# A four-layer graph network: the order of ScalarE's copies in the L3 edge pass, and VectorE's products and scores in the L2 messages

### What is the reference?

```python
# L2, per edge (ms, mv: 64 scalars and 32 three-vectors, source row + destination row)
h = silu(_ln(edge_scalars @ rw1 + rb1, rg1, rbe1)); h = silu(_ln(h @ rw2 + rb2, rg2, rbe2))
w1, w2, w3, w4, w5 = split(h @ rw3 + roff)             # 64, 64, 32, 32, 32
o0a = w1 * ms;  o0b = w4 * (dot(mv, Y1) / SQ3)
o1a = (w2 * ms)[:, :, None] * Y1;  o1b = w3 * mv;  o1c = w5 * cross(mv, Y1) / SQ2
ls, lv = _eq_lin(concat(o0a, o0b), concat(o1a, o1b, o1c), lin_ws, lin_bs, lin_wv)
alpha, vs = ls[:, :64], ls[:, 64:]
a = einsum(_smooth_leaky(alpha), alpha_dot)            # 0.6 x + 0.4 x tanh(x / 2), 8 heads
# ... softmax of a over the edges of a node, weighted sum of vs and lv

# L3, per edge (xs, xv: the destination's row)
w0, w1, w2, w3, w4 = split(relu(edge_feature @ W_fc1) @ W_fc2)
out0a = w0 * xs;  out0b = w3 * dot(xv, sh1) / SQRT3
out1a = (w1 * xs)[:, :, None] * sh1;  out1b = w2 * xv;  out1c = w4 * cross(xv, sh1) / SQRT2
agg = segment_sum(concat(...), src)
```

### What does the change do?

L3: `spread(g, 1)` moves ahead of the copies and evacuations in ACT's group. L2: the columns of the message rows and of the weights are laid out anew, so that two DVE products become one of 160 columns; ACT makes a second copy of the 64 scalar columns for it (`double`), with two new semaphores. In `finish` the factor 0.4 goes into `dots` once, and one operation computes (tanh + 1.5) * dots where two did. The first two operations of `finish` move ahead of `norm`. The tables' columns are ordered on the host to match.

```diff
@@ pair_pass, ACT
                     spread(g, 0)
                     if more:
                         hidden(g + 1, nb)
+                    spread(g, 1)
+                    if more:
                         copies(g + 1, nb)
                     evacuate(g, 0)
                     evacuate(g, 1)
-                    spread(g, 1)
                     evacuate(g, 2)
                     evacuate(g, 3)
@@ message_phase, tiles and set-up
-        m = [sb(f"m{b}", [P, TG, FEAT + 4 * NV]) for b in range(2)]
+        m = [sb(f"m{b}", [P, TG, R_]) for b in range(2)]
...
-        per = 2 * (13 + 7 + 5)
+        per = 2 * (13 + 7 + 4)
+        MS, MD = 6 * NV, 6 * NV + 2 * NS
...
+                nc.vector.tensor_scalar(dots[:, :], dots[:, :], 0.4, None, ALU.mult).then_inc(s["centred"], 1)
@@ geometry, DVE
-                    done = c.mark(nc.vector.tensor_tensor(m[b][:, :, 0:FEAT], Gs[b][:, :, :], Gd[b][:, :, :], ALU.add))
-                    v = m[b][:, :, NS:FEAT]
+                    done = c.mark(nc.vector.tensor_tensor(m[b][:, :, 3 * NV:6 * NV + NS], Gs[b][:, :, :], Gd[b][:, :, :], ALU.add))
+                    v = m[b][:, :, 3 * NV:6 * NV]
...
                     done()
+                    dve.sem_inc(s["m_added"], 1)
@@ product, DVE
+                    dve.wait_ge(s["m_doubled"], i * 2 + b + 1)
                     w = WB[q]
                     yield
-                    nc.vector.tensor_tensor(R[q][:, 192:320].rearrange("p (m c) -> p m c", c=NS), w[:, 0:2 * NS].rearrange("p (m c) -> p m c", c=NS),
-                                            m[b][:, t, 0:NS].unsqueeze(1).to_broadcast([P, 2, NS]), ALU.mult)
+                    nc.vector.tensor_tensor(R[q][:, MS:R_], w[:, 0:2 * NS + NV], m[b][:, t, MS:R_], ALU.mult)
                     yield
-                    nc.vector.tensor_tensor(R[q][:, 320:352], w[:, 128:160], m[b][:, t, FEAT + 3 * NV:FEAT + 4 * NV], ALU.mult)
-                    yield
...
@@ finish, DVE
-                    done = c.mark(nc.vector.tensor_scalar(th[b][:, :, :], th[b][:, :, :], 0.4, 0.6, ALU.mult, ALU.add))
+                    done = c.mark(nc.vector.scalar_tensor_tensor(th[b][:, :, :], th[b][:, :, :], 1.5, dots[:, :].unsqueeze(1).to_broadcast([P, TG, H]), ALU.add, ALU.mult))
                     yield
                     turned_u = c.mark(...)
-                    yield
-                    done()
-                    done = c.mark(nc.vector.tensor_tensor(th[b][:, :, :], th[b][:, :, :], dots[:, :].unsqueeze(1).to_broadcast([P, TG, H]), ALU.mult))
@@ step, DVE
                     between = product(i, b, 2)
+                    rest = None
+                    if k is not None:
+                        rest = finish(c, *((k, 0) if b else (k, 1)))
+                        next(rest)
+                        next(rest)
                     if following:
                         norm(c, i * 2 + b + 2, following, after, between)
                     whole(between)
-                    if k is not None:
-                        whole(finish(c, *((k, 0) if b else (k, 1))))
+                    if rest is not None:
+                        whole(rest)
                     whole(product(i, b, 3))
@@ message_phase, ACT
+                def double(i, b):
+                    act.wait_ge(s["m_added"], i * 2 + b + 1)
+                    nc.scalar.activation(m[b][:, :, MS + NS:MD], m[b][:, :, MS:MS + NS], ACT.Copy).then_inc(s["m_doubled"], 1)
...
                     results(i, b, 2)
+                    if following:
+                        double(*following)
                     results(i, b, 3)
```

More of the change, by code:

```diff
@@ L1291, in message_phase @@
     H = 64
-    names = ["w_loaded", "centred", "in_free0", "in_free1", "in_loaded0", "in_loaded1", "at_loaded0", "at_loaded1", "h_ready", "square_ready",
+    names = ["w_loaded", "centred", "in_free0", "in_free1", "in_loaded0", "in_loaded1", "at_loaded0", "at_loaded1", "h_ready", "square_ready", "m_added", "m_doubled",
              "norm_ready", "tr_ready", "hid_done", "w_ready", "dve_step", "r_ready", "rt_ready", "rt_copied", "u_ready",
@@ L1468, in geometry @@
                     done()
-                    done = c.mark(nc.vector.tensor_tensor(m[b][:, :, FEAT + 3 * NV:FEAT + 4 * NV], t3[:, :, 0:NV], t1[:, :, 2 * NV:3 * NV], ALU.add))
+                    done = c.mark(nc.vector.tensor_tensor(m[b][:, :, MD:MD + NV], t3[:, :, 0:NV], t1[:, :, 2 * NV:3 * NV], ALU.add))
                     yield
@@ L1476, in geometry @@
                     done()
-                    c.link(nc.vector.tensor_tensor(m[b][:, :, FEAT:FEAT + 3 * NV], t1[:, :, :], t2[:, :, :], ALU.subtract))
+                    c.link(nc.vector.tensor_tensor(m[b][:, :, 0:3 * NV], t1[:, :, :], t2[:, :, :], ALU.subtract))
                     dve.sem_inc(in_free[b], 1)
@@ L1489, in product @@
                     dve.wait_ge(s["rt_ready"], tile(i, b, max(t - 1, 0)))
+                    dve.wait_ge(s["m_doubled"], i * 2 + b + 1)
                     w = WB[q]
                     yield
-                    nc.vector.tensor_tensor(R[q][:, 192:320].rearrange("p (m c) -> p m c", c=NS), w[:, 0:2 * NS].rearrange("p (m c) -> p m c", c=NS),
-                                            m[b][:, t, 0:NS].unsqueeze(1).to_broadcast([P, 2, NS]), ALU.mult)
+                    nc.vector.tensor_tensor(R[q][:, MS:R_], w[:, 0:2 * NS + NV], m[b][:, t, MS:R_], ALU.mult)
                     yield
-                    nc.vector.tensor_tensor(R[q][:, 320:352], w[:, 128:160], m[b][:, t, FEAT + 3 * NV:FEAT + 4 * NV], ALU.mult)
-                    yield
-                    nc.vector.tensor_tensor(R[q][:, 0:192].rearrange("p (k m c) -> p m k c", m=2, c=NV), w[:, 160:224].rearrange("p (m c) -> p m c", c=NV).unsqueeze(2).to_broadcast([P, 2, 3, NV]),
-                                            m[b][:, t, NS:FEAT + 3 * NV].rearrange("p (m k c) -> p m k c", m=2, c=NV), ALU.mult).then_inc(s["r_ready"], 1)
+                    nc.vector.tensor_tensor(R[q][:, 0:MS].rearrange("p (k m c) -> p m k c", m=2, c=NV), w[:, 160:224].rearrange("p (m c) -> p m c", c=NV).unsqueeze(2).to_broadcast([P, 2, 3, NV]),
+                                            m[b][:, t, 0:MS].rearrange("p (m k c) -> p m k c", m=2, c=NV), ALU.mult).then_inc(s["r_ready"], 1)
                 def finish(c, i, b):
@@ L1537, in step @@
                         whole(geometry(c, *following, tile(i, b, 0)))
+                dve.wait_ge(s["centred"], 12)
                 head = Chain(dve, s["dve_step"])
@@ L1620, in _ @@
                 square(0, None, (0, 0))
+                double(0, 0)
                 hidden(0, 0, 0)
@@ L1701, in _ @@
                 pe.wait_ge(s["w_loaded"], 16 * loads)
-                pe.wait_ge(s["centred"], 11)
+                pe.wait_ge(s["centred"], 12)
                 pe.wait_ge(s["ones_ready"], 8)
@@ L2432, in layout @@
     q = {k[7:]: v for k, v in n.items() if k.startswith("L2_gnn_")}
-    a["L2_pre"] = np.concatenate([pre_weights(q["msrc_ws"], q["msrc_wv"]), pre_weights(q["mdst_ws"], q["mdst_wv"])], 1)
+    halves = [pre_weights(q["msrc_ws"], q["msrc_wv"]), pre_weights(q["mdst_ws"], q["mdst_wv"])]
+    a["L2_pre"] = np.concatenate([part for w in halves for part in (w[:, NS:], w[:, :NS])], 1)
     a["L2_pre_scale"] = half_scales(1.0, 1.0)
     a["L2_pre_b"] = np.zeros((1, 2 * FEAT), np.float32)
-    a["L2_pre_b"][0, FEAT:FEAT + NS] = q["mdst_bs"]
+    a["L2_pre_b"][0, FEAT + 3 * NV:2 * FEAT] = q["mdst_bs"]
     def norm_rows(w0, b0, w1):
@@ L2444, in layout @@
     r3 = np.concatenate([q["rw3"], q["roff"][None]])
-    a["L2_rw3"] = np.concatenate([r3[:, 64:128], r3[:, 0:64], r3[:, 160:192], r3[:, 128:160], r3[:, 192:224]], 1)
+    a["L2_rw3"] = np.concatenate([r3[:, 64:128], r3[:, 0:64], r3[:, 160:192], r3[:, 192:224], r3[:, 128:160]], 1)
     def bias_first(w):
@@ L2456, in layout @@
         first, column = 64 * k, 32 * k
-        lin[first:first + NV, column:column + NV] = q["lin_wv"][NS:NS + NV]
-        lin[first + NV:first + 2 * NV, column:column + NV] = q["lin_wv"][NS + NV:]
-        sc[first + NV:first + 2 * NV] = 2 ** -0.5
+        lin[first:first + NV, column:column + NV] = q["lin_wv"][NS + NV:]
+        lin[first + NV:first + 2 * NV, column:column + NV] = q["lin_wv"][NS:NS + NV]
+        sc[first:first + NV] = 2 ** -0.5
     lin[192:256, 96:128] = q["lin_wv"][0:NS]
```

### What does the profiler show before the change?

The page is one execution under the profiler, slowest core; times in us unless marked ns, Lnnn a source line. Parts: engine busy times, 40 slices in busy tenths (PEclk is TensorE's granted clock), DMA queues, the critical chain, the costliest instruction groups (busy, mean ns, idle before and its releaser), DMA issues. The chain is left out here.

```text
span 9862.9 us, 201982 instructions
## 1 busy us (share of the span) xinstructions
PE 6408.0 (65%) x43513; PEld 4479.4 (45%) x43514; DVE 6475.1 (66%) x18341; ACT 3235.4 (33%) x10775; POOL 5169.6 (52%) x4618
## 2 busy tenths in 40 slices
PE   5676654677752477777777777113355688888884
PEld 2444432555542266666666666100022344455443
DVE  4777753566653488888888888145533577777775
ACT  1000001100000155555555555000011366666663
POOL 2777762777763156656555565000030377777772
PEclk6888875766665588888888888555555799999997
DMA  2555552444447133333333333235533499999996
GB/s 65 152 152 152 153 152 80 111 116 116 115 112 88 37 83 83 84 83 84 83 83 83 83 84 81 46 99 158 158 44 119 96 150 149 149 148 155 148 149 156
DMA packets 1146394, 1095.31 MB, mean 111 GB/s; under 512 B 289281, under 2 KB 1033308, under 8 KB 1145958
## 3 DMA queue, kind: packets, MB, share of 16 engines
q0 software_dynamic: 306480, 560.26, 29.4%
q1 hardware_dynamic: 587382, 410.08, 15.0%
q10 hardware_dynamic: 252480, 124.41, 4.7%
HBM read 627.94 MB, written 469.43 MB: 111 GB/s over the span
## 5 line engine op out<-in xcount | busy, mean ns | idle before, releaser
L922 POOL DMA_INDIRECT agg<-L3p_msg,L3p_idx x832 | 1392.3, 1673 | 579.7 <-ACT L3p_msg L1043 398.0
L1403 POOL DMA_INDIRECT msg_Gs<-table_s,msg_mi x808 | 816.5, 1010 | 1133.3 <-DMA msg_y<-direction 947.1
L551 POOL DMA_INDIRECT L0u_G<-table_short,L0u_mi x912 | 899.8, 987 | 424.3 <-issue 243.1
L551 POOL DMA_INDIRECT L1u_G<-table_short,L1u_mi x912 | 892.9, 979 | 433.3 <-issue 256.0
L1404 POOL DMA_INDIRECT msg_Gd<-table_d,msg_mi x808 | 839.7, 1039 | 273.5 <-issue 273.5
L1096 PE MATMUL psum<-L3p_prod,L3p_S 128*128 128x480 f32 x1664 | 796.4, 603 | 213.1 <-ACT L3p_prod L1036 182.6
L1679 PE MATMUL psum<-msg_wl,msg_RT 128*128 128x128 f32 (+1 forms) x4848 | 874.3, 329 | 57.9 <-ACT msg_RT L1580 53.0
L1679 PEld LDWEIGHTS psum<-msg_wl,msg_RT 128*128 128x128 f32 (+1 forms) x4848 | 809.7, 242 | 122.3 <-ACT msg_RT L1580 93.0
L1036 ACT ACTIVATE L3p_prod<-L3p_prod,pair_y 128x64 f32<-128x64 f32 x2496 | 635.9, 336 | 1.7 <-DVE L3p_prod L950 1.7
L1654 PE MATMUL psum<-ident,msg_xn 128*128 128x128 f32 x808 | 235.2, 389 | 583.7 <-DVE msg_xn L1439 580.7
L1043 ACT ACTIVATE L3p_msg<-psum 128x480 f32<-128x480 f32 x832 | 474.3, 570 | 383.1 <-PE psum L1096 230.2
(11 more groups left out here) (487 smaller groups left out, 16709.3 us busy)
## 6 DMA issues: line engine op xcount, KB each, us to landing
partial<-L0u_acc SPq DMA_DIRECT2D x228, 320.0 KB
values<-msg_V ACTq DMA_DIRECT2D x202, 320.0 KB
L3p_row<-rows SPq DMA_DIRECT2D x832, 64.0 KB
partial_count<-L1u_acc SPq DMA_DIRECT2D x228, 226.0 KB
att_V<-values ACTq DMA_DIRECT2D x456, 80.0 KB, 2.3
att_V<-values SPq DMA_DIRECT2D x456, 80.0 KB, 2.4
L3p_at<-in_tile SPq DMA_DIRECT2D x832, 32.0 KB
msg_at<-in_attr SPq DMA_DIRECT2D x202, 130.0 KB
```

The source lines that it names most:

```text
L551: pool.indirect_dma_start(G[m][:, j, :], None, table, bass.IndirectOffsetOnAxis(mi[m][:, j:j + 1], 0)).then_inc(gathered[m], 16)
L922: pool.indirect_dma_start(agg[t], bass.IndirectOffsetOnAxis(idx[b][:, t:t + 1], 0), msg[t][:, :], None, compute_op=ALU.add).then_inc(added ...
L1403: pool.indirect_dma_start(Gs[b][:, t, :], None, table_s, bass.IndirectOffsetOnAxis(mi[b][:, t:t + 1], 0)).then_inc(gathered[b], 16)
```

### How fast was the old version?

| | |
|---|---|
| time, median of 3 | 9850.38 us (9846.4 to 9866.86) |
| the profiled execution | 9864.68 us, span 9862.9 us |
| busy, of the span | PE 65%, PEld 45%, DVE 66%, ACT 33%, POOL 52% |
| granted TensorE clock, mean | 0.76 |
| chain of waits that ended last | a closing stretch only, DVE and PE 1% each |

### What was predicted before the run?

It took L2 as bound by a loop through ACT and PE with no engine full, and L3 by PE at 88% with DMA at 0.92. 9850 - 40 (L2) - 70 (L3) = 9740 us, range 9615 to 9835.

### What happened to the run time?

Change in run time: -1.1%.

| | before | after |
|---|---|---|
| time, median of 4 | 9857.74 us (9846.4 to 9866.86) | 9748.44 us (9739.06 to 9752.21) |
| ratio | | 0.9892, 95% interval 0.9879 to 0.9905 |
| the profiled execution: span | 9862.9 us | 9737.3 us |
| L2 messages, first to last product (DVE) | 2766.6 us | 2669.9 us |
| L3 scatters, first to last (POOL) | 1906.2 us | 1873.6 us |

The change saves 109 us of 9858 (the four runs of before are those of the table ahead of the prediction and one more). The two profiled executions differ by 126 us; in them the L2 messages are 97 us shorter and the L3 pass 33 us.

The account below looks back on a forecast made before the run.

Parts of the forecast that it names:

- 40 us from the L2 messages: L2 messages: the ACT and PE loop loses an estimated 0.2 us in each of 202 groups, 40 us in all.
- 70 us from the L3 pass: L3 pass: less than half of PE's 174 us wait for scaled copies is saved, 70 us.
- the loop: L2 messages, no engine full: a chain through PE and ACT repeats, ending in DVE's 0.77 us wait for the square.
- ACT's extra copy: L2: falls into a wait for PE; on the loop instead, 0.4 us x 202 = 80 us, 9930 us; slower 0.06.
- would get there late anyway behind its own copies: L2: ACT's store, 0.27 us after DVE's values, is late regardless, so the loop loses 0.1 to 0.3 us per group.
- The norm, which was to lose up to 0.18 us: L2 on DVE: one small product of 0.18 us inside the norm leaves the loop.
- 0.2 us was counted: L2 loop: estimated saving per group within 0.1 to 0.3 us, times 202 for 40 us.
- The prediction's step: L2: ACT's store is late anyway behind its copies, so sooner values save at most the 0.27 us gap.
- DMA at 0.92 leaves 8% at most: L3 pass: DMA share and scatters keeping pace limit the gain to less than half of 174 us, 70 us.
- PE's wait for the scaled copies: L3 pass: PE's avoidable idle time before the sums, 173.6 us, 0.88 us per group; less than half counted, 70 us.

### Why was the prediction right in its sum and wrong in its parts?

The prediction gave 9740 us, 40 us from the L2 messages and 70 us from the L3 pass. The kernel took 9748 us, so the sum of 110 us met 109 us measured. That was luck, as its two parts missed by some 45 us each, in opposite directions: with the L3 change alone the kernel took 24 us less, which leaves 85 us for the L2 messages (97 us between the two traces). The main cause of the result is in the L2 messages: VectorE ends the values 1.17 us sooner after the norm, and what waits for that is released sooner. On ACT this is the store, with the hidden layer, projection and square behind it. On PE it is the product of the step's last tile, which stands behind `finish` on VectorE.

**What held.** It named the loop: norm, PE, ACT's first hidden layer, the store, the second hidden layer, the projection, the next layer, the square, for which VectorE waits. ACT's extra copy did not lengthen it: VectorE waits for that copy 110.8 us in all, but in 143 of 181 steps it still waits for the square after that, and in the other 38 its waits for the copy are 5 us together.

**The step that failed in L2: the store "would get there late anyway behind its own copies", so that the loop loses 0.1 to 0.3 us.** In the kernel before, the store came less than 0.3 us (mean 0.20) after VectorE's last operation of `finish` in all 175 steps between 3600 and 6000 us: that operation released it. ACT's own work was not what it waited for. After the change `finish` ends 1.17 us sooner (2.29 us after the norm's product instead of 3.46) and the store comes 0.33 us sooner on average; only then does its own place on ACT hold it, 1.04 us behind the end of `finish`. The norm, which was to lose up to 0.18 us, became 0.09 us longer. The stretch from the second hidden layer to the square, from which the sum took nothing, became 0.21 us shorter. Together the step is 13.24 us instead of 13.71: 0.47 us where 0.2 us was counted.

The average hides three kinds of step, by where PE's granted clock was at its lower level (1.2 instead of 2.4 GHz). Two steps of the kernel before, then two of the changed one, from product to product (us, busy time of PE, PEld, DVE, ACT and POOL, granted clock, DMA share, GB/s):

```profile
...
4999.53:5012.81 13.28, 9.71 (x64) 8.73 (x64) 11.46 (x42) 7.04 (x25) 7.31 (x8) 0.87 0.32 80
4984.85:4999.53 14.68, 11.06 (x64) 10.20 (x64) 11.70 (x41) 7.04 (x25) 9.39 (x10) 0.77 0.33 84
...
5134.18:5146.77 12.59, 8.47 (x64) 7.57 (x64) 10.88 (x36) 7.34 (x26) 7.68 (x8) 1.00 0.35 91
5081.51:5095.00 13.49, 9.82 (x64) 9.12 (x64) 11.17 (x36) 7.45 (x26) 9.59 (x10) 0.87 0.36 91
...
```

Mean step in us, and how many steps, in the stretch from 3600 to 6000 us (under 0.7 us at the lower level is not counted; "before" has the kernel with the L3 change alone behind the comma, whose L2 code is the same):

| lower level of PE's clock | before | fewer operations only | move only | the change | before, store late |
|---|---|---|---|---|---|
| nowhere in these parts | 13.17 (2), 13.25 (11) | 12.95 (18) | 12.81 (40) | 12.55 (23) | 12.43 (1) |
| only ahead of the second hidden layer | 13.31 (125), 13.34 (100) | 13.35 (119) | 13.19 (73) | 13.32 (68) | 12.66 (85) |
| also from there to the square | 14.80 (47), 14.73 (62) | 14.89 (38) | 14.40 (63) | 13.35 (89) | 14.64 (89) |

The prediction's step fails most clearly in the first kind: the store comes 0.9 us sooner and the step is 0.6 to 0.7 us shorter. In the second kind it holds: the store comes only 0.13 us sooner, 1.25 us behind `finish`, as the wait for PE's projection ahead of it on ACT now ends last, and the step is not shorter. The third kind has most of the gain. There PE waited 0.65 us per step for VectorE's last product; PE's waits for the products, 66.0 us in the kernel before, are 3.1 us after the change. But the clock differs too: from the second hidden layer to the square it was 0.67 on average in these steps before and 0.81 after. How much of this kind's gain is the earlier product and how much the clock stays open, since no run changes one alone.

**Which edit did it.** Moving the two operations ahead of the norm, with nothing else, brought 50 us; the merged operations with the old order brought 19 us. The sum, 69 us, is below the 85 us of both together, by less than the intervals of these runs (9 to 17 us either way) can settle. In the steps without the lower clock level the two add up: 0.4 us for the move, 0.3 us for the fewer operations, 0.7 us for both. The place on VectorE counts for more than the number of operations. The merge of the score operations took away the cheaper of two: the one with a constant took 318 ns for 256 elements, the product with `dots` 415 ns, and the merged one takes 419 ns. The Trainium skill, page "VectorE: DVE Perf Modes", section "The perf-mode tier table (the rule you actually need)", has float32 `tensor_scalar` at twice the rate of `tensor_tensor` for 2048 elements; the two durations here go the same way, with less between them.

**Why taking the store away does not do the same.** With the store and the load behind it moved to the end of ACT's step the kernel took only 24 us less, though `finish` no longer stood ahead of the second hidden layer. Steps of the second kind became 0.65 us shorter; there VectorE, which had waited 0.59 us for the square, hardly waits any more, and its own chain is last. But 89 of 175 steps, instead of 47 of 174, were of the third kind, and with PE's clock at 0.65 and VectorE's last product still behind `finish` they stayed at 14.64 us. The change puts 0.42 + 0.55 us of VectorE's work into the wait for the square and brings that product forward, so it shortens VectorE's chain and PE's as well as ACT's. With the move alone VectorE also waits for the square in fewer steps, 111 of 177:

```profile
...
DVE msg_rstd L1436 <- ACT msg_sq L1571: 121.5, 111, 2.6
...
```

**The step that failed in L3: "DMA at 0.92 leaves 8% at most".** PE's wait for the scaled copies, 174 us, was to fall by less than half, for lack of DMA. It fell by 73 us, but the time by only 24 us. PE then waited 80 us for ACT's evacuations, so its idle time before the sums stayed at 201 and 202 us, and ACT waited 524 us instead of 144 us for the scatter of the group before to land: the message has one buffer per tile. What the 24 us consist of is not shown; part may be the clock, as the L3 pass took 1880 to 1906 us in four traces with the old order, at a granted clock of 0.97 to 0.99, and 1863 and 1874 us in two with the new one, at 1.00 and 0.99. That the DMA engines were the limit did not hold. With two sets of buffers on top of the change the kernel took 9572 us, the L3 scatters 1696 us instead of 1906, 11% less than before, at 168 GB/s. With two sets, the order itself is worth 71 us (1767 to 1696 us): the 70 us that were counted, held back by a buffer that the sum did not look at. The Trainium skill, page "Perfetto Trace Analysis", section "Identifying the Most-Contended Engine", says to judge DMA by HBM utilization, because with 16 DMA engines occupancy is misleading; the runs agree, a busy share of 0.92 still left 11%.

### What carries over to other kernels?

When a DMA issue sits in the middle of an engine's order, look in every step at what ended last before it: here VectorE's result by 0.2 us, 175 times out of 175, and moving independent work out from in front of that result gained more than removing operations. Before counting a shorter wait as time, see how far the next chain is behind (0.90 us per step here). Before explaining an average, split the steps by the granted clock: the same change saved 0.6 us in one kind of step and nothing in another. When an engine waits for a transfer to land, try a second buffer before blaming bandwidth: here it brought 177 us where the reordering brought 24.

### What did the runs show of the hardware?

In this kernel the issue of a DMA on ACT did not wait until the copies ahead of it in program order had run. The timeline of the changed kernel, where the store L1604 stands behind L1592, L1593 and L1594:

```profile
...
5016.96 0.88 PE L1692 MATMUL psum<-msg_wl,msg_RT 128*128 128x128 f32 x6
...
5018.07 0.41 ACTq L1604 DMA_DIRECT2D values<-msg_V  x1
...
5018.36 0.22 ACT L1592 ACTIVATE msg_th<-psum 128x64 f32<-128x64 f32 x1
...
5018.57 0.34 ACT L1594 ACTIVATE msg_U<-psum 128x192 f32<-128x192 f32 x1
...
```

PE ends the projection at 5017.84, the store is issued at 5018.07, and the copies that wait for the same projection and stand ahead of the store run from 5018.36. So the wait for PE held the store, and the time of the copies did not. Between 3600 and 6000 us the store came over 0.6 us behind `finish` in 131 of 181 steps, each time 0.18 to 0.26 us after the end of that projection, and in 52 of the 181 it started before the first of those copies.

The DMA engines moved 151 GB/s at a busy share of 0.93 and 168 GB/s at 0.99, with the same bytes and the same shapes: 11% more for 0.06 of the share. The share of the L3 stretch is one sum over two sources, 72.7% for POOL's scatters and 19.1% for SP's loads in the kernel before. The Trainium skill, page "DMA: Bandwidth & Descriptors", section "Issuing engines are not separate DMA queues", says that transfers run on the same 16 engines whoever starts them; the two shares, from 8600 to 9200 us, add up to the 0.92 of that stretch.
